# A decoder layer pipelined over 16 blocks: scores on another PSUM bank and in earlier slots, row maxima turned one step sooner

**Profiler page.** The page is one execution under the profiler, slowest core; times in us unless marked ns, Lnnn a source line. Parts: engine busy times, 40 slices in busy tenths (PEclk is TensorE's granted clock), DMA queues, the critical chain, the costliest instruction groups (busy, mean ns, idle before and its releaser), DMA issues.

```text
span 823.2 us, 16883 instructions
## 1 busy us (share of the span) xinstructions
PE 707.0 (86%) x5442; PEld 494.7 (60%) x5442; DVE 642.1 (78%) x1602; ACT 378.4 (46%) x716; POOL 561.8 (68%) x566
## 2 busy tenths in 40 slices
PE   2563898989898998989899998989999898989792
PEld 1242575757575675757576675757576575757571
DVE  5649678887879787887879788887978888787772
ACT  1240444455454544455454455455454455445452
POOL 8126677877778696777768597777778697763452
PEclk9999799999999998999999899999899999999996
DMA  3854342324243422324243333324342332302000
GB/s 106 227 169 152 119 156 80 142 82 171 91 163 110 150 90 93 140 78 172 90 162 108 111 108 106 145 71 162 107 162 84 109 134 84 124 14 105 14 14 13
DMA packets 57657, 92.97 MB, mean 113 GB/s; under 512 B 5392, under 2 KB 45200, under 8 KB 55568
## 3 DMA queue, kind: packets, MB, share of 16 engines
q1 hardware_dynamic: 57616, 92.45, 33.7%
HBM read 74.86 MB, written 17.04 MB: 112 GB/s over the span
## 4 chain that ended last, share of the span: by engine, by line
POOL 26%; PE 25%; issue 21%; DVE 21%; ACT 3%; DMA 2%; POOLq 1%; DVEq 1%; SPq 0%; ACTq 0%
POOL hid_l L436 8%; POOL picked L408 7%; POOL picked L410 5%; DVE hid L754 5%; DVE smax L686 4%; PE ps_moe L852 3%; PE ps_hid L841 3%; PE ps_moe L853 3%; PE ps_moe L855 3%; DVE hid_l L734 2%; POOL x2b L459 2%; PE ps_hid L843 2%; PE ps_hid L842 2%; POOL picked L420 2%; PE ps_score L895 2%
## 5 line engine op out<-in xcount | busy, mean ns | idle before, releaser
L542 ACT ACTIVATE hid_h<-hid 128x512 fp32r<-128x512 f32 x256 | 159.9, 630 | 235.8 <-DVE hid L754 234.9
L754 DVE SCALAR_TENSOR_TENSOR hid<-ps_hid,gates 128x512 f32<-128x512 f32 x256 | 175.6, 686 | 67.1 <-POOL hid_l L436 37.5
L436 POOL TENSOR_TENSOR hid_l<-hid,hid_h 128x512 fp32r<-128x512 f32 x128 | 164.0, 1281 | 91.1 <-ACT hid_h L542 51.5
L841 PE MATMUL ps_hid<-x1h,win_h 128*128 128x512 f32 x256 | 112.9, 441 | 15.1 <-DVE hid L754 10.6
L852 PE MATMUL ps_moe<-hid_h,wout_h 128*128 128x512 f32 x256 | 121.9, 476 | 0.0
L408 POOL TENSOR_SCALAR picked<-ge 128x256 f32<-128x256 int32 x128 | 109.5, 855 | 7.6 <-DMA ge<-in_gate_e 2.2
L855 PE MATMUL ps_moe<-hid_l,wout_h 128*128 128x512 f32 x256 | 105.8, 413 | 2.4 <-POOL hid_l L436 2.0
L410 POOL TENSOR_TENSOR picked<-picked,gw 128x256 f32<-128x256 f32 x128 | 99.8, 780 | 10.7
L853 PE MATMUL ps_moe<-hid_h,wout_l 128*128 128x512 f32 x256 | 105.4, 412 | 0.0
L734 DVE TENSOR_TENSOR hid_l<-hid,hid_h 128x512 fp32r<-128x512 f32 x128 | 95.9, 749 | 9.5 <-ACT hid_h L542 8.1
L842 PE MATMUL ps_hid<-x1h,win_l 128*128 128x512 f32 x256 | 101.9, 398 | 0.0
(11 more groups left out here) (94 smaller groups left out, 1040.7 us busy)
## 6 DMA issues: line engine op xcount, KB each, us to landing
gates<-gate_dram SPq DMA_DIRECT2D x16, 2048.0 KB, 7.2
k_stack<-k_dram SPq DMA_DIRECT2D x16, 384.0 KB, 3.5
k_heads<-k_dram SPq DMA_DIRECT2D x64, 96.0 KB
q_stack<-q_dram SPq DMA_DIRECT2D x16, 384.0 KB, 3.6
q_heads<-q_dram SPq DMA_DIRECT2D x64, 96.0 KB
xt<-in_x_t SPq DMA_DIRECT2D x16, 256.0 KB, 3.0
k_dram<-k_parts SPq DMA_DIRECT2D x16, 256.0 KB, 2.0
q_dram<-q_parts SPq DMA_DIRECT2D x16, 256.0 KB, 2.0
```

What stands on the lines that cost most here:

```text
L436: nc.gpsimd.tensor_tensor(hid_l[:, c % HB, :], hid[:, c % HB, :], hid_h[:, c % HP, :].bitcast(F32), ALU.subtract).then_inc(low_odd, 1)
L542: nc.scalar.activation(hid_h[:, c % HP, :], hid[:, c % HB, :], ACT.Copy).then_inc(high_done, 1)
L754: nc.vector.scalar_tensor_tensor(out=hid[:, c % HB, :], in0=ps_hid[c % 2][:], scalar=0.0, in1=gates[:, s.eu, c // 2, :], op0=ALU.max, op1= ...
L841: nc.tensor.matmul(ps_hid[c % 2][:], win_h[:, w], x1h[:, s.eu, :], start=True, stop=False)
```

**Starting point.**

| | before |
|---|---|
| median of 3 runs | 826.13 us (824.54 to 827.72) |
| profiled execution, its own time | 825.02 us |
| its span | 823.2 us |
| mean granted TensorE clock | 0.961 |
| TensorE matmul busy | 707.0 us (86%) |
| VectorE busy | 642.1 us (78%) |
| GpSimd busy | 561.8 us (68%) |
| ScalarE busy | 378.4 us (46%) |

**Reference program.**

```python
x = layernorm(x + attention(x))     # 16 heads of 8; scores q.k/sqrt(8) + ALiBi bias, softmax, output projection
x = layernorm(x + experts(x))       # 8 experts of 256: relu(x W_in), times W_out, each weighted by its gate
x = layernorm(x + x @ W[idx] + b[idx])   # one of 8 matrices, chosen by argmax(log_softmax(logits) + gumbel)
# gate[token, e] = sum over 64 picks of weight * (expert index == e)
```

**Patch.**

- The scores go to one bank, `ps_gate` (which the turned expert output and the gate rows use in slot 1), instead of the two of `ps_score`. Score j waits for maximum j-1. The logits keep `ps_score` to themselves.
- The eight scores and maxima lie one each in slots 4 to 11 (before: slots 9 to 15).
- The maxima are turned in slot 13 of the same step, split in slots 13 and 14, and sent by DMA at the end of the step; before, this opened the following step.
- The logits, exponentials, weighted sums and normalisations start in slot 0 (before: slot 2) and end in slot 8 (before: 10). The first attention step has no table of its own any more.
- GpSimd's gate picks and the bias addition move by slots, and some of the other operations (keys, values, the turned attention output, the layer norms' statistics) by one to two. Three `expert_out` and GpSimd `hid_l` positions change within their slots.

```diff
@@ -57,35 +57,45 @@
 
 ROWS_SLOT = 1
 
-PICK_SLOTS = {1: (0, 1), 2: (2,), 4: (3, 4), 6: (5, 6), 8: (7,)}
-TREE_SLOTS = {8: (0,), 11: (1,), 12: (2, 3), 14: (4,)}
-GATE_SLOT = 14
-
-SCORE_SLOTS = {9: (0,), 10: (1,), 11: (2,), 13: (3, 4), 14: (5,), 15: (6, 7)}
-MAX_SLOTS = {10: (0,), 11: (1,), 12: (2,), 13: (3,), 14: (4, 5, 6), 15: (7,)}
-
-LOGIT_SLOTS = {2: (0, 1), 4: (2, 3), 6: (4, 5), 8: (6, 7)}
-FIRST_LOGIT_SLOTS = {2: (0, 1), 3: (2, 3), 5: (4, 5), 7: (6, 7)}
-WEIGH_SLOTS = {3: 0, 6: 1, 7: 2, 9: 3}
-NORM_SLOTS = {4: 0, 6: 1, 8: 2, 10: 3}
-SETUP_B = 5
-SETUP_END = 30
-
-K_SLOT, Q_SLOT, V_SLOT = 9, 11, 3
-KL_SLOT, QL_SLOT = 9, 12
-
-X2_SLOT, X2T_SLOT, FFN_SLOT, SUM_SLOT, STAT_SLOT, SHIFT_SLOT, Y_SLOT = 3, 5, 7, 7, 8, 12, 12
-
-RSTD1_SLOT, X2B_SLOT, RSTD2_SLOT, RSTD0_SLOT = 3, 4, 11, 12
+PICK_AT = (2, 2, 3, 5, 5, 7, 7, 7)
+TREE_AT = (8, 11, 12, 12, 14)
+GATE_SLOT = 15
+
+SCORE_AT = (4, 5, 6, 7, 8, 9, 10, 11)
+MAX_AT = (4, 5, 6, 7, 8, 9, 10, 11)
+LOGIT_AT = (0, 0, 1, 2, 2, 3, 5, 6)
+EXP_AT = (0, 0, 1, 1, 2, 4, 5, 6)
+WEIGH_AT = (1, 3, 5, 7)
+NORM_AT = (2, 4, 6, 8)
+MAXT_SLOT, MH_SLOT, ML_SLOT = 13, 13, 14
+
+
+def due_at(table, c):
+
+    return [n for n, slot in enumerate(table) if slot == c]
+
+
+SETUP_B = 6
+SETUP_END = 31
+
+K_SLOT, Q_SLOT, V_SLOT = 8, 11, 1
+KL_SLOT, QL_SLOT = 8, 12
+
+X2_SLOT, X2T_SLOT, FFN_SLOT, SUM_SLOT, STAT_SLOT, SHIFT_SLOT, Y_SLOT = 3, 6, 7, 7, 7, 12, 13
+
+RSTD1_SLOT, X2B_SLOT, RSTD2_SLOT, RSTD0_SLOT = 3, 6, 10, 13
 VAR1_SLOT, SHIFT1_SLOT, SHIFT0_SLOT, X1_SLOT = 2, 3, 14, 14
 
 
-EO_FIRST = (3, 5, 10, 13)
+EO_FIRST = (3, 10)
 HIGH_LAST = (4, 10, 13)
 LOW_LAST = (5,)
-POOL_FIRST = (1, 3, 11, 13)
-
-OT_SLOT, WO_SLOT = 11, 12
+POOL_FIRST = (3, 11)
+
+OT_SLOT, WO_SLOT, SUM0_SLOT, VAR0_SLOT = 9, 12, 12, 13
+VAR2_SLOT = 10
+X1T_SLOT, X1L_SLOT = 15, 15
+XB_SLOT = 0
 
 
 class Step:
@@ -346,13 +356,6 @@
                 sp.dma_start(gates[:, s.au, :, :], gate_dram[s.au:s.au + 1].broadcast_to([P, E, BLK])).then_inc(gates_in, 16)
 
             def step(s):
-                if s.attend:
-
-
-                    sp.wait_ge(ml_done, s.ab + 1)
-                    for n, src in enumerate((mh, ml)):
-                        sp.dma_start(q_heads[ROWS + n:ROWS + n + 1, :, :, :].rearrange("o g h c -> o (g h) c"),
-                                     src[:, :]).then_inc(max_in, 16)
                 if s.project and s.fixed != -2 and s.fixed != -1:
                     heads_k(s.pb, s.pu)
                 if s.fixed == -1:
@@ -385,6 +388,11 @@
                         stack_q(s.qb, s.qu)
                     if s.fixed == -3:
                         heads_q(s.qb, s.qu)
+                if s.project:
+                    sp.wait_ge(ml_done, s.pb + 1)
+                    for n, src in enumerate((mh, ml)):
+                        sp.dma_start(q_heads[ROWS + n:ROWS + n + 1, :, :, :].rearrange("o g h c -> o (g h) c"),
+                                     src[:, :]).then_inc(max_in, 16)
                 if s.finish:
                     sp.wait_ge(ln_out[2], s.fb + 1)
                     sp.dma_start(out[s.fb], y).then_inc(stored, 16)
@@ -445,11 +453,12 @@
                     if s.fixed == -1:
                         pool.wait_ge(s_set, SETUP_B)
                     pool.wait_ge(ld_xtok[s.au], 16 * s.ah + 16)
-                    nc.gpsimd.tensor_tensor(xtok[:, s.au, :, :], xtok[:, s.au, :, :],
-                                            attn_bias.unsqueeze(1).broadcast_to([P, NT, D]), ALU.add).then_inc(xb_done, 1)
                 for c in range(SLOTS):
                     if s.experts and c % 2 == 0 and c > 0 and c - 1 in POOL_FIRST:
                         low_part(s, c - 1)
+                    if s.attend and c == XB_SLOT:
+                        nc.gpsimd.tensor_tensor(xtok[:, s.au, :, :], xtok[:, s.au, :, :],
+                                                attn_bias.unsqueeze(1).broadcast_to([P, NT, D]), ALU.add).then_inc(xb_done, 1)
                     if s.finish and c == RSTD1_SLOT:
                         rstd(1, s.fb)
                     if s.finish and c == X2B_SLOT:
@@ -459,9 +468,9 @@
                         nc.gpsimd.tensor_tensor(x2b[:], x2, ffb[:].unsqueeze(1).broadcast_to([P, NT, D]),
                                                 ALU.add).then_inc(x2b_done, 1)
                     if s.project:
-                        for e in PICK_SLOTS.get(c, ()):
+                        for e in due_at(PICK_AT, c):
                             pick_expert(s, e)
-                        for n in TREE_SLOTS.get(c, ()):
+                        for n in due_at(TREE_AT, c):
                             sum_gates(s, n)
                         if c == GATE_SLOT:
                             last_sum(s)
@@ -542,11 +551,6 @@
                 nc.scalar.activation(hid_h[:, c % HP, :], hid[:, c % HB, :], ACT.Copy).then_inc(high_done, 1)
 
             def step(s):
-                if s.attend:
-                    act.wait_ge(pe_maxt, s.ab + 1)
-                    if due(32 * s.ab):
-                        act.wait_ge(max_in, 32 * s.ab)
-                    nc.scalar.activation(mh[:], ps_pf[0:H, :], ACT.Copy, scale=1.0 / MAXSCALE).then_inc(mh_done, 1)
                 for c in range(SLOTS):
                     if s.experts and c not in HIGH_LAST:
                         high_part(s, c)
@@ -568,13 +572,18 @@
                         act.wait_ge(pe_moet, s.fb + 1)
                         nc.scalar.activation(turned[:], ps_pf[:], ACT.Copy).then_inc(x2t_done, 1)
                     if s.attend:
-                        for j in (FIRST_LOGIT_SLOTS if s.fixed == -1 else LOGIT_SLOTS).get(c, ()):
+                        for j in due_at(EXP_AT, c):
                             exps(s, j)
                     if s.attend and c == OT_SLOT:
                         act.wait_ge(pe_ot, s.ab + 1)
                         if due(s.ab):
                             act.wait_ge(pe_op, s.ab)
                         nc.scalar.activation(o_t[:], ps_at[:], ACT.Copy).then_inc(ot_done, 1)
+                    if s.project and c == MH_SLOT:
+                        act.wait_ge(pe_maxt, s.pb + 1)
+                        if due(32 * s.pb):
+                            act.wait_ge(max_in, 32 * s.pb)
+                        nc.scalar.activation(mh[:], ps_pf[0:H, :], ACT.Copy, scale=1.0 / MAXSCALE).then_inc(mh_done, 1)
                     if s.finish and c == Y_SLOT:
                         scale_out(2, s.fb, y)
                     if s.attend and c == X1_SLOT:
@@ -583,7 +592,7 @@
                         setup_more()
                     if s.fixed == -1 and c == 7:
                         setup_logs()
-                    if s.attend and c == 15:
+                    if s.attend and c == X1T_SLOT:
                         act.wait_ge(pe_x1t, s.ab + 1)
                         nc.scalar.activation(x1h[:, s.au, :], ps_at[:], ACT.Copy).then_inc(x1h_done, 1)
                     if s.experts and c in HIGH_LAST:
@@ -626,7 +635,8 @@
                     for j in range(NT):
                         for b in range(2):
                             r = slice(L * b, L * b + L)
-                            nc.vector.tensor_copy(vals_v[r, par, j, b, :, :, HD], dec[r])
+                            last = nc.vector.tensor_copy(vals_v[r, par, j, b, :, :, HD], dec[r])
+                did(last)
 
             def setup_more():
                 for n in range(2, 4):
@@ -684,7 +694,7 @@
                     if due(b):
                         dve.wait_ge(pe_maxt, b)
                 nc.vector.tensor_reduce(smax[:, j // 2, 8 * (j % 2):8 * (j % 2) + 8],
-                                        ps_score[j % 2][:].rearrange("p (h k) -> p h k", k=L), AX.X,
+                                        ps_gate[:].rearrange("p (h k) -> p h k", k=L), AX.X,
                                         ALU.max).then_inc(max_done, 1)
 
             def normalise(s, j):
@@ -739,9 +749,9 @@
 
                     if s.finish and c == VAR1_SLOT:
                         dve.wait_ge(ln_stat[1], s.fb + 1)
-                    if s.finish and c == STAT_SLOT + 1:
+                    if s.finish and c == VAR2_SLOT:
                         dve.wait_ge(ln_stat[2], s.fb + 1)
-                    if s.attend and c == WO_SLOT + 1:
+                    if s.attend and c == VAR0_SLOT:
                         dve.wait_ge(ln_stat[0], s.ab + 1)
                     if s.experts:
 
@@ -757,18 +767,18 @@
                     if s.finish and c == VAR1_SLOT:
                         variance(1, s.fb)
                         add_eps(1, s.fb)
-                    if s.finish and c == STAT_SLOT + 1:
+                    if s.finish and c == VAR2_SLOT:
                         variance(2, s.fb)
                         add_eps(2, s.fb)
-                    if s.attend and c == WO_SLOT + 1:
+                    if s.attend and c == VAR0_SLOT:
                         variance(0, s.ab)
                         add_eps(0, s.ab)
                     if s.attend and c == SHIFT0_SLOT:
```

(59 more changed lines are left out.)

**Forecast.** TensorE was taken as fullest engine (45.67 of 50 us). Of at most 2.9 us a step gained (1.9 scores, 0.47 turning, 0.5 clock), half stays: 1.45 us over some 16 steps, 23 us, giving 803 us (784 to 826).

**Effect.** New time over old: 1.0237, so slower.

The changed kernel takes 845.27 us (median of 4 runs, 842.45 to 849.67), the kernel before 825.99 us (median of 4). The ratio is 1.0237, with a 95% interval of 1.0186 to 1.0289: 19 us slower. The profiled execution took 843.90 us, its span is 842.1 us, and the mean granted TensorE clock 0.957.

A forecast was written before the change was run, and what follows sets the result against it.

The forecast's parts named there:

- TensorE's wait before the scores: Before the score matmuls: 1.9 us a step of TensorE idle time, nearly all released by VectorE's row maxima, would go.
- the turning of the maxima: At the step boundary, ahead of the next step's first hidden matmul: 0.47 us a step would go.
- 0.5 us of clock: TensorE's granted clock, 0.97, costing about 1.3 us a step: 0.5 us of it would be regained.
- The prediction's 44.5 us: Length of a step in the kernel before, from 256 first hidden matmuls between 89.8 and 799.2 us, 16 a step.
- half of 2.9 us a step is given back: Slots 4 to 8: 2.7 us of moved maxima beside GpSimd's low parts, and the single bank, leave 1.45 us gained.
- The strongest way to the other side: Single bank makes TensorE and VectorE alternate in eight slots: net loss 1 us a step, 16 us, 842 us; slower 0.21.

**Why the prediction was wrong.**

The prediction was 803 us (784 to 826), and 845.27 us was measured. It added up what a step would win and gave half of that back; two costs that it had put at nothing made the loss, and the first is the main one. First, the new slots let GpSimd's gate tree (the additions that sum the picked gate weights) collide with VectorE's subtraction hid_l, the low part of the hidden layer, for which a matmul of the experts waits and behind which VectorE's next operations stand. With the two long additions cut away, the changed steps are 13.8 us faster than the old ones; with them they are 6.2 us slower. Second, the fill of the pipeline, ahead of the first expert step, became 12.4 us longer. In figures, from the traces:

| from one kernel to the other | as they are | with the first two tree additions cut |
|---|---|---|
| start of the first hidden matmul | +12.4 us | +13.5 us |
| first to last hidden matmul | +6.2 us | -13.8 us |
| after it | +0.3 us | +0.1 us |
| span | +18.9 us | -0.2 us |

- **That TensorE's wait before the scores (1.9 us a step), the turning of the maxima (0.47 us) and 0.5 us of clock would go:** the wait went, from 1.62 to 0.10 us in a steady step, and with it 0.84 us before the gate rows. The turning was only moved: TensorE still does it, in slot 13, and is busy 43.14 us a step, before 43.08. In place of the waits that went others came, 1.11 us before the turning of x1 (the layer norm's output, which the next step's first hidden matmul needs) and 0.94 us before a matmul that takes GpSimd's low part, so that the idle time is 3.78 us a step instead of 3.49 and the step 46.91 us instead of 46.57. (The prediction's 44.5 us is the mean over all steps, with the shorter first and last ones.) Most of the wait for x1 comes with the collision: with the first two tree additions cut it is 0.21 us, and the changed kernel's step is then 44.20 us against 45.22 in the old kernel with the same cut. So the new slots are worth about 1 us a step, but only where the tree is out of the way. Moving that layer norm one slot earlier took the wait for x1 to nothing and the kernel to 836.49 us, but not by less waiting: the idle time rose to 4.11 us a step, and the gain came from the clock.
- **That half of 2.9 us a step is given back, by the maxima in slots with GpSimd's low parts:** this is the step that failed. The place was right, the mechanism and the size were not. All eight maxima moved, not four, but they did not grow (0.686 us each, before 0.680). What grew is the subtraction beside them: VectorE's hid_l in slots 9 and 11 took 1.97 and 1.69 us, before 0.68 and 1.09, because it started while GpSimd added up gates, and it waited for that addition's end. With the first two additions cut to a sixteenth, the changed kernel took 804.95 us, and with fills of equal length in their place, which read nothing, 804.86 us: GpSimd's time cost nothing, the overlap 40 us. Per steady step that is 2.86 us, half of it TensorE's waits (3.78 to 2.35 us a step) and half its busy time for the same matmuls (43.14 to 41.70 us), which is the clock: it stood at half for 3.2 us a step and then not at all. The old kernel with the same cut took 805.75 us, 22 us less than uncut. So the changed steps win 13.8 us where the tree is out of the way, about 0.9 us a step and not 1.45, and with the tree they lose 20 us more to it than the old ones (35.2 against 15.2 us).
- The page "SBUF — State Buffer" of the Trainium skill says in its section "Who interferes with whom" that a VectorE instruction with two SBUF inputs contends with a GpSimd instruction that reads SBUF, not with one that only writes it, that the shared ports are locked exclusively, and that the order of issue decides which of the two blocks. For the additions the trace agrees: 1.95 us beside an addition, ending 0.54 us after it, against 0.68 us beside the fills. It does not hold for every GpSimd instruction that reads SBUF: beside GpSimd's comparison, which has one input, the subtraction took 0.67 to 0.78 us (the last section has the figures).
- **What was not in the sum at all, the fill:** 12.4 us. The eight scores of block 0 run in one bank one after the other, 1.43 us from score to score, with the projections of K and Q between them, and their maxima are done 5.5 us later; and the first attention step has no table of its own any more. With the old order in the three steps ahead of the experts the first hidden matmul started at 90.3 us instead of 102.2 and the kernel took 835.84 us, 9.4 us less. Of the 12 us, 5.1 came back with the steps of block 0's scores alone (841.32 us), the rest with the first attention step. What the bank and what the slots cost in it was not separated.
- **The strongest way to the other side, that the single bank would cost 1 us a step for 842 us:** near the measured time, but by luck, for the cause is another. In the steady steps the scores wait 0.10 us for the maxima. If the bank costs anything, it is in the fill.
- **The clock:** the prediction took 0.5 us a step as regained. It was not: the granted clock over the run was 0.957, before 0.961, and in the steady steps it stood at half for 3.2 us a step, before 3.1. With the layer norm a slot earlier it was 0.98 and never fell in eleven steady steps, although TensorE was idle longer; so idle time alone does not tell when it falls, and what does was not separated.

What stays open: whether the 15.2 us that the old steps lose to the tree have the same cause, for there no fills were put in its place; whether the clock stayed up in the cut kernels for their shorter waits or for the other values that incomplete gates bring; and which single collision costs how much (slot 9, slot 11, or the layer norm's shift beside GpSimd's low part, 1.23 us after the change and 1.03 before) was not separated either. Between kernels whose steady steps are the same, first to last hidden matmul differed by 5 us (715.6, 720.0, 720.6 us), so the 6.2 us of the uncut steps is a rough figure; the 13.8 us with the cut is well above that.

**What to carry to other kernels.**

Idle time before an instruction is worth only what the next thing in line would not wait for anyway: follow the chain past it to the end of the stage before counting it. Here the new slots took away 2.4 us a step of such waits; with the collision out of the way that was worth about 1 us a step, and with it nothing. When operations move between slots, lay the instructions of VectorE and GpSimd side by side in time: a two-operand subtraction of 0.68 us beside a long GpSimd addition becomes 1.95 us, and a count of busy time by engine won't forecast it. And look at the first steps of a pipeline by themselves; a schedule that is balanced for the steady state can cost more there than it wins.

**What the runs showed of the hardware.**

- A fill on GpSimd (0.51 us, back to back with additions of 0.25 us) left VectorE's subtraction at 0.68 us; an addition of 2.38 us in the same place made it 1.95 us. In the kernel as changed, 25 of these subtractions overlapped a tree addition and GpSimd's subtraction behind it, with a median of 1.945 us (1.757 to 2.185).
- The wait lasts for what is left of the addition. In the kernel as changed, 30 of VectorE's subtractions began beside a GpSimd addition or product of two inputs, with 0.19 to 1.63 us of it left, and were held; every one of them ended 0.55 us after it. In three others the two began within 0.02 us of each other, and GpSimd's was the longer one (1.27 us instead of 0.73, 1.86 and 1.87 instead of 1.29).
- Not every read holds VectorE. In the kernel before, 17 subtractions began with 0.51 to 0.70 us left of GpSimd's comparison of the expert indices (one input, from SBUF). They took 0.67 to 0.78 us; held to its end as above, they would have taken 1.06 to 1.25. An example, VectorE's and then GpSimd's line:

```profile
367.86 0.67 DVE L734 TENSOR_TENSOR hid_l<-hid,hid_h 128x512 fp32r<-128x512 f32 x1
```

```profile
367.56 0.85 POOL L408 TENSOR_SCALAR picked<-ge 128x256 f32<-128x256 int32 x1
```

- Order decides who waits: in 13 of 16 steps of the kernel before, VectorE's hid_l started 0.14 us ahead of the first tree addition and kept its 0.68 us, and that addition took 2.78 to 2.79 us; in the three steps without such an overlap it took 2.32 to 2.36.
- Even a shift of 4 elements a partition took 1.22 to 1.23 us where it began just behind the start of GpSimd's subtraction, ending 0.02 us after it, and 0.16 us where GpSimd ran nothing.
